# Group means clamped by VectorE straight out of PSUM, without ScalarE's copy

## The edit

ScalarE's copy of the means is removed. VectorE's clamp reads the PSUM pair and writes the bf16 scale; what waited for the copy now waits for the clamp (`scale_done`). The signs of chunk 14 move ahead of the last reciprocal, those of chunk 15 from unit 2 to unit 1, the products and sums of both follow one unit sooner, and the absolute values of chunk 16 are taken ahead of the first unit.

```diff
-SIGN_UNIT = {0: 14, 2: 15} | UNIT_CHUNK
-SUM_UNIT = {n + 1: m for n, m in SIGN_UNIT.items()}
+SIGN_UNIT = {1: 15} | UNIT_CHUNK
+SUM_UNIT = {0: 14} | {n + 1: m for n, m in SIGN_UNIT.items()}
...
-            def copy_means(n, at):
-                act.wait_ge(mean_done, n + 1)
-                if n > 1:
-                    act.wait_ge(signed, n - 1)
-                act.activation(w_scale[:, n % 2, :].rearrange("p (j n) -> p j n", j=2), pair[at][:, :, :], ACT.Copy) \
-                    .then_inc(mean_copied, 1)
...
-                copy_means(2 * b, B23)
...
-                copy_means(2 * b + 1, B01)
...
-            copy_means(14, B23)
             copy_sums(last)
-            copy_means(15, B67)
             act.wait_ge(w_in[KD], 16)
+            double_abs(16)
...
-                if n + 1 in UNIT_CHUNK:
-                    copy_means(UNIT_CHUNK[n + 1], B67)
...
                 scale = w_scale[:, k, :]
-                dve.wait_ge(mean_copied, n + 1)
-                dve.tensor_scalar(scale, scale, 1e-8, None, ALU.max).then_inc(scale_done, 1)
+                at = B67 if n > 14 else B01 if n % 2 else B23
+                dve.wait_ge(mean_done, n + 1)
+                dve.tensor_scalar(scale.rearrange("p (j n) -> p j n", j=2), pair[at][:, :, :], 1e-8, None, ALU.max) \
+                    .then_inc(scale_done, 1)
...
             x2_low(2)
+            quantize_signs(14)
             invert(B - 1)
...
-                pe.wait_ge(mean_copied, 2 * b + 1)
+                pe.wait_ge(scale_done, 2 * b + 1)
                 score_products(b, 2, 0, B23)
...
-                    pe.wait_ge(mean_copied, 2 * b + 2)
+                    pe.wait_ge(scale_done, 2 * b + 2)
                     out_projection(2)
...
-                    pe.wait_ge(mean_copied, 2 * b + 2)
+                    pe.wait_ge(scale_done, 2 * b + 2)
                     row_products(b + 2, 0, 0, B01)
...
-                    pe.wait_ge(mean_copied, 15)
+                    pe.wait_ge(scale_done, 15)
...
-                    pe.wait_ge(mean_copied, 17 if UNIT_OUT[n] == 6 else 16)
+                    pe.wait_ge(scale_done, 17 if UNIT_OUT[n] == 6 else 16)
                     out_projection(UNIT_OUT[n])
...
-                    pe.wait_ge(mean_copied, UNIT_CHUNK[n + 1])
+                    pe.wait_ge(scale_done, UNIT_CHUNK[n + 1])
...
                     group_means(UNIT_CHUNK[n + 1], B67)
...
-            pe.wait_ge(mean_copied, W_CH)
+            pe.wait_ge(scale_done, W_CH)
```

More of the change, by code:

```diff
@@ L181, in layer @@
             sem(n) for n in ("sc_done", "exp_done", "pvc_done", "pv_copied", "rec_done", "o_done"))
-        abs_done, mean_done, mean_copied, scale_done, mask_done, sign_done, signed, hat_done, rest_done, w_done = (
-            sem(n) for n in ("abs_done", "mean_done", "mean_copied", "scale_done", "mask_done", "sign_done", "signed",
+        abs_done, mean_done, scale_done, mask_done, sign_done, signed, hat_done, rest_done, w_done = (
+            sem(n) for n in ("abs_done", "mean_done", "scale_done", "mask_done", "sign_done", "signed",
                              "hat_done", "rest_done", "w_done"))
```

## What the kernel has to compute

```python
def ternary_quant(w_fp32, g=64):
    w = w_fp32.astype(jnp.bfloat16)
    w_g = w.reshape(-1, g)
    scale = jnp.clip(jnp.mean(jnp.abs(w_g), axis=-1, keepdims=True), 1e-08, None)
    q = jnp.clip(jnp.round(w_g / scale), -1, 1)
    w_hat = (q * scale).reshape(w.shape)
    return w + jax.lax.stop_gradient(w_hat - w)

# x + attention(layernorm(x), ctx) -> x2;  then, with w_gate_up and w_proj quantised:
# x2 + rms_norm(silu(gate) * up) @ w_proj
```

## Where the time went without the edit

| | before |
|---|---|
| time, median of 3 | 397.02 us (396.53 to 397.12) |
| profiled execution: time / span | 396.01 us / 394.2 us |
| TensorE matmuls busy | 372.4 us (94%) |
| VectorE busy | 275.8 us (70%) |
| ScalarE busy | 164.2 us (42%) |
| GpSimd busy | 50.3 us (13%) |
| chain that ended last | TensorE 70%, issue 14%, VectorE 8%, ScalarE 4% |

### Its profile

One profiled execution on the slowest core, in us unless ns is written; L12 is line 12 of the kernel. 1 busy time (PEld: TensorE's weight loads), 2 busy tenths in 40 slices (PEclk: granted clock), 3 DMA queues, 4 the chain that ended last, 5 costly groups with the idle time before them and its releaser, 6 DMA issues.

```text
span 394.2 us, 5813 instructions
## 1 busy us (share of the span) xinstructions
PE 372.4 (94%) x2286; PEld 182.8 (46%) x2304; DVE 275.8 (70%) x466; ACT 164.2 (42%) x240; POOL 50.3 (13%) x47
## 2 busy tenths in 40 slices
PE   7689999999999999999999998999999999999796
PEld 2644544545454545453434455565444444444242
DVE  0801334797979797979878487789978888889501
ACT  1041113818181818181634644356643355334100
POOL 0320010041414141414111000000000000100000
PEclk9699999999999999999999999999999999999999
DMA  8996019980202020000000000000000000000101
GB/s 214 348 172 123 0 55 227 239 172 2 80 0 80 2 73 7 3 0 2 0 2 0 2 1 3 0 2 0 2 1 0 0 2 2 0 27 27 55 27 53
DMA packets 13190, 19.77 MB, mean 50 GB/s; under 512 B 1727, under 2 KB 9279, under 8 KB 13163
## 3 DMA queue, kind: packets, MB, share of 16 engines
q1 hardware_dynamic: 9212, 12.52, 10.3%
q0 software_dynamic: 3152, 6.29, 8.7%
q10 hardware_dynamic: 799, 0.60, 0.7%
HBM read 23.78 MB, written 1.84 MB: 65 GB/s over the span
## 4 chain that ended last, share of the span: by engine, by line
PE 70%; issue 14%; DVE 8%; ACT 4%; DMA 3%; SPq 1%; POOLq 0%; POOL 0%; DVEq 0%; ACTq 0%
PE pair L1011 13%; PE pair L740 7%; PE pair L731 6%; PE pair L806 6%; PE pair L724 6%; PE pair L1037 5%; PE pair L785 5%; PE pair L717 5%; PE pair L793 4%; PE pair L759 4%; DMA wv_sb<-wv 3%; DVE wqo L652 2%; PE pair L800 2%; DVE row_max L488 2%; ACT e_sb L360 2%
## 5 line engine op out<-in xcount | busy, mean ns | idle before, releaser
L1011 PE MATMUL pair<-x2t,w_sb 128*128 128x384 f16 (+1 forms) x512 | 99.6, 352 | 0.0
L488 DVE TENSOR_REDUCE row_max<-pair 112x2 f32<-112x750 f32 x64 | 57.7, 934 | 40.6 <-PE pair L747 40.3
L1011 PEld LDWEIGHTS pair<-x2t,w_sb 128*128 128x128 bf16 x512 | 50.0, 98 | 47.8 <-issue 2.0
L360 ACT ACTIVATE e_sb<-pair 125x896 f32<-125x896 f32 x48 | 42.2, 917 | 17.7 <-PE pair L765 16.9
L740 PE MATMUL pair<-k_sb,q_all 32*112 32x375 f32 x256 | 36.5, 513 | 2.5 <-ACT e_sb L360 1.5
L430 ACT ACTIVATE ffn_f<-pair 128x384 f32<-128x384 f32 (+1 forms) x32 | 17.3, 539 | 32.1 <-PE pair L1011 31.8
L724 PE MATMUL pair<-wv_sb,ctx_sb 128*125 128x128 f32 x192 | 24.9, 291 | 4.3 <-DMA wv_sb<-wv 4.3
L724 PEld LDWEIGHTS pair<-wv_sb,ctx_sb 128*125 128x125 f32 x192 | 24.5, 205 | 6.2 <-DMA wv_sb<-wv 4.9
L510 DVE RECIPROCAL rec<-pair 128x448 f32<-128x448 f32 x8 | 23.6, 2950 | 3.7 <-PE pair L793 3.7
L731 PE MATMUL pair<-xo_t,wqo 128*128 128x448 f32 x64 | 25.4, 547 | 0.8 <-ACT xo_t L347 0.8
L365 ACT ACTIVATE w2abs<-w_sb 128x1024 bf16<-128x1024 bf16 x24 | 25.3, 1056 | 1.1 <-DVE w_hat L524 1.1
(11 more groups left out here) (96 smaller groups left out, 477.8 us busy)
## 6 DMA issues: line engine op xcount, KB each, us to landing
ctx_sb<-ctx_t SPq DMA_DIRECT2D x8, 750.0 KB, 4.5
w_sb<-w_gu POOLq DMA_DIRECT2D x4, 1024.0 KB, 11.2
w_sb<-w_proj POOLq DMA_DIRECT2D x1, 2048.0 KB, 26.5
x_sb<-x SPq DMA_DIRECT2D x7, 256.0 KB, 9.7
out<-wqo SPq DMA_DIRECT2D x7, 256.0 KB, 2.0
wqo<-wq SPq DMA_DIRECT2D x1, 1024.0 KB, 12.6
wqo<-wo SPq DMA_DIRECT2D x1, 1024.0 KB, 14.3
q_bias<-max_sb SPq DMA_DIRECT2D x32, 1.8 KB
```

Of the source, the lines that this page charges most:

```text
L360: act.activation(e_v[:, c, 2 * p:2 * p + 2, :], pair[at][0:KC, :, 0:RS], ACT.Exp).then_inc(exp_done, 1)
L488: dve.tensor_reduce(row_max[:, 2 * p:2 * p + 2, r], pair[at][0:S, :, 0:NKEY], AX_X, ALU.max) \
L1011: last = pe.matmul(bank[to][:, 0:cols], w_gu_v[:, j, c, col:col + P], x2t[:, part, c, at:at + cols], start=(c == 0 and part == 0), stop=(c ...
```

## Timing with the edit

The edit cost 1.8% of the run time.

The changed kernel took 403.72 us (median of 4 runs, 402.57 to 405.65) against 397.02 us: slower, by 6.7 us between the medians; the ratio over all runs is 1.0176 (95% interval 1.0134 to 1.0218). The profiled execution took 402.57 us with a span of 400.5 us; the span grew by 6.3 us.

A forecast was written before the change was run, and what follows sets the result against it. The prediction took TensorE to bound the kernel where the change acts. Its terms, 2.8 + 0.6 - 1.0 + 1.9 = 4.3 us slower, gave 401.3 us, range 398.5 to 403.3.

The forecast's parts named there:

- the two large waits: TensorE's predicted waits: 2.8 us at output projection 2 in the last attention step, 1.9 us over chunks 18 to 20.
- The clamp out of PSUM: VectorE's clamp, reading 1024 float32 elements from PSUM, should take about 1.2 us instead of 0.42, 0.8 us more per chunk.
- the rival: Clamp reads PSUM at twice the rate, about 0.7 us; about 396.9 us, not slower (chances: faster 0.05, within 0.2% 0.07).
- The wait at output projection 2: Last attention step: chunk 13's clamp, queued behind an attention add, ends at 199.9; TensorE waits about 2.8 us.
- The six attention steps before: VectorE no longer waits for the copy, nearly paying for longer clamps; loss about 0.1 us each, 0.6 in all.
- Moving chunks 14 and 15 a unit earlier: Feed-forward stage: most of the 1.47 us wait at 243.08 goes; about 1.0 us gained after a new 0.4 us wait.
- The later feed-forward units: VectorE is already full, so group means wait for later, longer clamps: about 1.9 us of new waits over chunks 18 to 20.

## Afterwards

### Why the prediction went the right way and fell short

The prediction said slower, by 4.3 us, with 398.5 to 403.3 us as its range. The measured 403.72 us is 6.7 us slower and lies above the range. The direction and the places of the two large waits were right; the price of the first and the size of the second were too low.

The main cause is that the clamp, standing in VectorE's in-order queue, now frees the PSUM banks that the ScalarE copy had freed sooner (for chunk 13 at about 197.1 us, where the clamp ended at about 199.9). At one place that cost 4.2 us: output projection 2 waited 2.8 us for chunk 13's clamp, which stood behind a residual add, and then ran 1.4 us longer at a granted clock of 0.50 (5.11 us instead of 3.70). With chunk 13's means alone copied by ScalarE again, that stage took 27.62 us, as before the change, instead of 31.85. With the same wait put into the kernel before, and no work added, the stage took 31.89 us, so the wait alone makes both parts, the idle time and the slower projection. With the residual add moved behind the clamp, which stayed as long, the wait was 1.06 us, the clock held, and the stage cost 1.1 us. The other loss, 3.1 us, came in the later feed-forward units, where the longer clamps met a VectorE that was already busy 24.5 of 25.6 us; 1.3 us were gained in the first units.

Point by point:

- The clamp out of PSUM was to take about 1.2 us, worked out from other reads of PSUM. It took 1.218 us, so the rival, a read at twice the rate in about 0.7 us, did not hold. The Trainium skill, "VectorE: DVE Perf Modes", section "Why PSUM operands drop a tier", says that float32 operands in PSUM run at the 1x rate, one element a cycle, and the same page's section on the TRN2 errata gives VectorE a clock of 0.96 GHz; an estimate from these two is 1.04 ns an element. This case's trace agrees, with (1218 - 934) / (1024 - 750) = 1.04 ns.
- The wait at output projection 2 was to be 2.8 us, and it was 2.79. The step that failed is the price put on it: the prediction counted only the wait, 2.8 us, and the matmuls behind it lost a further 1.4 us to the lower clock, so the place cost 4.2 us. That is the largest single part of the shortfall. The Trainium skill, "TensorE: Matmul & The Clock Gate", section "Part 1: The HAM clock gate", says that the low rate is the default and that activity releases it; here the traces agree, with a clock of 0.50 from 199.9 to 202.5 us, behind an idle stretch, and of 0.96 in the 3.5 us of work after that.
- The six attention steps before were to lose 0.6 us in all, as VectorE's wait for the copy nearly pays for the longer clamp. It paid in full: in the step from 130 us on VectorE had waited 1.48 and 0.22 us for the two copies, while two clamps grew by 0.8 us each, and from the means of chunk 1 to those of chunk 13 TensorE took 121.42 us before and after. In the kernel that kept only fifteen clamps out of PSUM (all but those of chunks 13 and 16 to 23) no stage was longer than before the change.
- Moving chunks 14 and 15 a unit earlier was to gain 1.0 us. It gained 1.28 us: every kernel with that order took 24.6 us there, both kernels without it 25.9. The part of the order is not shown by itself, since those kernels also clamp these two chunks out of PSUM.
- The later feed-forward units were to lose 1.9 us behind the clamps of chunks 18 to 20. They lost 3.12 us: 2.1 us at the means of chunks 19 to 21, which wait for those clamps, about as named, and 1.05 us more at the first sum of squares, which waits for VectorE's adds and which the prediction left out. The size was missed because only the bank waits were counted, where the queue's load was the limit: from the means of chunk 18 to that sum VectorE was busy 28.39 of 28.67 us. With the clamps put ahead of the units' products one of the bank waits went, but 2.55 of the 3.12 us stayed. With chunks 16 to 23 copied by ScalarE again the stage was back at 40.25 us, as before the change.

Corrected, the sum is 4.2 - 1.3 + 3.1 + 0.3, or 6.3 us, the growth of the span in the traces; the 0.3 us lie behind the first spread of the norm, were not in the prediction, and went when chunks 16 to 23 were copied again. That the miss was no larger is luck in part: 0.6 us expected and not lost, and 0.3 us more gained, stood against 1.4, 1.2 and 0.3 us left out.

### What to carry to other kernels

Whoever copies a PSUM bank out also frees it, so moving that read to another engine moves the bank's release to that engine's queue: look at what stands ahead of it there, chunk by chunk, before counting the work saved. Work taken off an engine with slack (ScalarE, busy 42%) need not gain anything: with chunks 0 to 12 clamped out of PSUM TensorE came no sooner to the means of chunk 13. Work added to an engine almost without slack costs most of its length: of 3.85 us more on VectorE in the later units, 3.1 became time. So such a change is decided chunk by chunk: with chunks 13 and 16 to 23 left with the copy, and chunks 14 and 15 moved, the kernel took 395.07 us, 0.9945 (0.9928 to 0.9962) of the time before. What can be placed of that gain lies where chunks 14 and 15 were moved, not at the other clamps.

### What the runs showed of the hardware that was not expected

A wait of 2.8 us cost TensorE a further 1.4 to 1.7 us, since the granted clock fell to 0.50 behind it, for 2.6 us or more; this was so in all four profiled kernels that had that wait (the projection behind it took 5.11 to 5.40 us instead of 3.70). Shorter waits were not all alike: 1.06 us and 1.47 us left the clock at 1.00, while 1.27 us ahead of a sum of squares was followed by a clock of 0.50 and a stage 1.7 us longer (13.17 instead of 11.48 us). Near the end of the program the same waits of at most 0.72 us left the clock at 1.00 in five of the eight profiled kernels, while in the other three it fell in the stretch behind them (to a mean of 0.57 over 4 us in two of them). What decides between them stays open.

The clock also goes with some of the spread between runs of one kernel: of 20 runs of the kernel before, the four with a mean granted clock of 0.995 or 0.996 took 395.6 to 395.9 us, and the five at 0.987 took 397.3 to 398.6 us.
